# Layer norm, turn and split of the tokens of three batches moved into the latent attention; out weights in a two-quarter ring

**Profiler page.** One profiled execution on the slowest core, in us unless ns is written; L12 is line 12 of the kernel. 1 busy time (PEld: TensorE's weight loads), 2 busy tenths in 40 slices (PEclk: granted clock), 3 DMA queues, 4 the chain that ended last, 5 costly groups with the idle time before them and its releaser, 6 DMA issues. The chain is left out here.

```text
span 1308.5 us, 18883 instructions
## 1 busy us (share of the span) xinstructions
PE 1122.9 (86%) x5605; PEld 843.2 (64%) x5605; DVE 963.7 (74%) x1911; ACT 702.2 (54%) x1402; POOL 422.2 (32%) x390
## 2 busy tenths in 40 slices
PE   5557678888552789999999999999999999958998
PEld 2145444443131568888888888888888888747887
DVE  5889869999681477777777777767676777548886
ACT  4788876666331466565656565656565656312111
POOL 3542004545440244343434343434333334200000
PEclk9866778999765799999999999999999999969999
DMA  8556780000279863343342434331624331060001
GB/s 293 154 179 218 256 267 1 33 33 1 80 234 311 274 193 109 89 148 102 100 125 61 121 113 122 106 106 52 184 68 131 89 86 33 9 227 25 33 32 49
DMA packets 81275, 158.58 MB, mean 121 GB/s; under 512 B 9389, under 2 KB 37831, under 8 KB 80967
## 3 DMA queue, kind: packets, MB, share of 16 engines
q1 hardware_dynamic: 79463, 152.17, 37.8%
q0 software_dynamic: 1760, 5.77, 1.5%
HBM read 85.55 MB, written 38.81 MB: 95 GB/s over the span
## 5 line engine op out<-in xcount | busy, mean ns | idle before, releaser
L1327 POOL TENSOR_TENSOR l_prob<-l_prob,l_rinv 128x512 f32<-128x512 f32 x256 | 266.2, 1040 | 482.6 <-DVE l_rinv L1492 482.6
L1451 ACT ACTIVATE l_pT<-l_psp 128x512 fp32r<-128x512 f32 x256 | 153.3, 599 | 241.7 <-PE l_psp L1369 241.6
L1382 PE MATMUL l_psc<-l_pT,l_kv 128*128 128x512 f32 x768 | 242.5, 424 | 0.0
L1500 DVE TENSOR_REDUCE l_nmax<-l_pss 128x1 f32<-128x512 f32 x256 | 174.9, 683 | 64.0 <-PE l_pss L1362 59.7
L1504 DVE TENSOR_TENSOR l_pT<-l_psp,l_pT 128x512 fp32r<-128x512 f32 x256 | 176.6, 690 | 59.3 <-ACT l_pT L1451 58.8
L1399 PE MATMUL l_pso<-l_outw,l_cT 128*128 (+1 forms) x768 | 207.8, 394 | 3.1 <-DVE l_acc L1517 3.1
L1456 ACT ACTIVATE l_prob<-l_pss,l_nmax 128x512 f32<-128x512 f32 x256 | 175.3, 685 | 46.4 <-DVE l_nmax L1500 40.6
L1399 PEld LDWEIGHTS l_pso<-l_outw,l_cT 128*128 128x128 f32 x768 | 143.9, 188 | 38.1 <-DVE l_acc L1517 4.8
L1369 PE MATMUL l_psp<-ident,l_prob 128*128 128x128 f32 x1024 | 157.5, 277 | 10.4 <-POOL l_prob L1327 10.2
L1362 PE MATMUL l_pss<-l_kst,l_qst 128*128 128x512 f32 x512 | 161.7, 398 | 2.0 <-ACT l_prob L1456 1.2
L1369 PEld LDWEIGHTS l_psp<-ident,l_prob 128*128 128x128 f32 x1024 | 125.5, 141 | 56.0 <-POOL l_prob L1327 27.8
(11 more groups left out here) (196 smaller groups left out, 1804.5 us busy)
## 6 DMA issues: line engine op xcount, KB each, us to landing
l_kst<-l_kpair SPq DMA_DIRECT2D x128, 256.0 KB, 4.4
l_aw<-s_a SPq DMA_DIRECT2D x32, 512.0 KB, 3.3
s_b<-w_bparts SPq DMA_DIRECT2D x16, 512.0 KB, 3.9
s_xT<-p_xT SPq DMA_DIRECT2D x16, 512.0 KB, 5.9
l_xT<-s_xT SPq DMA_DIRECT2D x16, 512.0 KB, 7.2
l_outw<-s_b SPq DMA_DIRECT2D x16, 512.0 KB, 7.2
w_outweights<-in_head_weights SPq DMA_DIRECT2D x16, 320.0 KB, 4.8
w_midweights<-in_head_weights SPq DMA_DIRECT2D x16, 288.0 KB, 4.5
```

The costliest lines, as they stand in the source:

```text
L1327: pool.tensor_tensor(prob[:, j % 4, :], prob[:, j % 4, :], rinv[:, j % 4:j % 4 + 1].broadcast_to([P, S]), ALU.mult).then_inc(normed, 1)
L1382: ins = pe.matmul(ps_c[:, slot, :], kv[:, x, c, :], pT[:, slot, y, c, :], start=(c == 0 and m == 0), stop=(c == TPB - 1 and m == 2))
L1451: act.activation(pT[:, (at // 4) % 2, 0, :, (at % 4) * P:(at % 4 + 1) * P], ps_p[:, at % 2, :].rearrange("p (c n) -> p c n", n=P), ACT.Cop ...
L1500: dve.tensor_reduce(nmax[:, j % 4:j % 4 + 1], ps_s[:, j % 2, :], AX_X, ALU.max, negate=True).then_inc(max_done, 1)
```

**Starting point.**

| | before |
|---|---|
| time, median of 3 runs | 1312.48 us (1310.07 to 1314.14) |
| profiled execution: time / span | 1310.33 us / 1308.5 us |
| mean granted TensorE clock | 0.917 of full speed |
| busy share: TensorE, VectorE, ScalarE, GpSimd | 86%, 74%, 54%, 32% |
| moved by DMA | 158.58 MB, mean 121 GB/s |
| a tile's store `s_xT<-p_xT`, issue to landing | 512 KB, median 5.9 us, 16 times |
| tokens `l_xT<-s_xT` | 512 KB, median 7.2 us, 16 times |

**Reference program.**

```python
x = x + L0_xattn(ctx, ctx, masks, layernorm(x))
x = x + L0_ffn(layernorm(x))                       # quantized, gated
x = x + L1_xattn(layernorm(x), ctx)                # latent attention
x = x + L1_ffn(layernorm(x))                       # 32 routed experts

def L1_xattn(hidden_q, kv_c):
    q_big  = einsum("bshk,hkq->bshq", (hidden_q @ Wq.T).reshape(b, s, H, K), w_kc_q)
    kv_rope = kv_c * cos + rotate_half(kv_c) * sin
    q_r    = einsum("bshq,hqr->bhsr", q_big, W_qr)
    k_r    = einsum("bld,hdr->bhlr", kv_rope, W_kr)
    attn   = softmax(einsum("bhsr,bhlr->bhsl", q_r, k_r))
    ctx_c  = einsum("bhsl,bld->bhsd", attn, kv_rope)
    return einsum("bhsd,hkd->bshk", ctx_c, w_kc_kv).reshape(b, s, H * K) @ Wo.T
```

**Modification.** The preparing stage makes the four tiles of the first batch only, and after them the keys and values of all four batches, in two buffers each. The twelve tiles of batches 2 to 4 are made inside the latent attention, one batch ahead: in each iteration of 32 units, the first eight units make one tile and the next eight another (load of the raw tile, statistics in unit 1, power on GpSimd in 2, normalizing in 3, four transposes into the idle `l_psqk` in 5, ScalarE's copy in 6, VectorE's low part in 7), and the tile is stored to `s_xT` from one buffer. The out weights have two quarter buffers instead of four, and each quarter is loaded again in every batch. One more iteration is unrolled. Cut to its core:

```diff
@@ stage_prepare
-            for n in range(NT):
+            for n in range(TPB):
                 sp.wait_ge(x_lo, n + 1)
-                sp.dma_start(xT_dram[n // TPB][n % TPB]..., xT[:, n % 4]...).then_inc(xT_stored[n % 4], 16)
-                if n % TPB == 2:
-                    b = n // TPB
-                    ... kv[b], kvT[b] stored from one buffer
+                sp.dma_start(xT_dram[0][n]..., xT[:, n]...).then_inc(xT_stored, 16)
...
+            for b in range(B):
+                sp.wait_ge(kv_lo, b + 1)
+                sp.dma_start(scr["kv"][b], kvs[:, b % 2]...).then_inc(kv_stored[b % 2], 16)
+                sp.wait_ge(kvT_lo, b + 1)
+                sp.dma_start(scr["kvT"][b], kvTs[:, b % 2]...).then_inc(kvT_stored[b % 2], 16)
@@ stage_latent_attention
-        out_w = sb("l_outw", [P, H, 2, D], F32R)
+        out_w = sb("l_outw", [P, 2, QUAD, 2, D], F32R)
...
+        x_raw = sb("l_xraw", [P, 2, D])
+        xn = sb("l_xn", [P, D])
+        xT_next = sb("l_xTnext", [P, KC, 2, P], F32R)
...
-            with eng.Fori(1, ITERS - 1) as n:
+            with eng.Fori(1, ITERS - 2) as n:
...
+        def ahead(n, j):
+            if j >= 2 * 8 or (isinstance(n, int) and n >= ITERS - 2):
+                return None, None
+            return 2 * n + j // 8, j % 8
...
-            def load_out(q):
-                for h in range(QUAD * q, QUAD * (q + 1)):
-                    sp.dma_start(out_w[:, h]..., scr["b"][h]).then_inc(out_loaded[q], 16)
+            def load_out(q, used=None):
+                if used is not None:
+                    sp.wait_ge(out_mm, used)
+                for k in range(QUAD):
+                    sp.dma_start(out_w[:, q % 2, k]..., scr["b"][QUAD * q + k]).then_inc(out_loaded[q % 2], 16)
...
+            def load_next(b, t):
+                if not isinstance(b, int) or b or t >= 2:
+                    sp.wait_ge(x_normed, TPB * b + t - 1)
+                sp.dma_start(x_raw[:, t % 2, :], one(x2, b + 1)[t]).then_inc(x_loaded[t % 2], 16)
+            def store_next(b, t):
+                sp.wait_ge(x_lo, TPB * b + t + 1)
+                sp.dma_start(one(xT_tiles, b + 1)[t]..., xT_next[:]...).then_inc(x_stored, 16)
...  batch(b), at head pair p
-                    if first and p < H // QUAD:
+                    if not last and p % 4 < 2:
+                        load_next(b, p // 4 * 2 + p % 4)
+                    if not last and p % 4 >= 2:
+                        store_next(b, p // 4 * 2 + p % 4 - 2)
+                    if first and p < 2:
                         load_out(p)
+                    elif not first and p == 0:
+                        load_out(3, TPB * (4 * b - 1))
+                    elif not first and p in (2, 4):
+                        load_out(p // 2 - 1, TPB * (4 * b + p // 2 - 1))
+                    elif p == 6:
+                        load_out(2, TPB * (4 * b + 2))
                     if p == HP - 1 and not last:
-                        sp.wait_ge(q_mm, HP * (b + 1))
+                        sp.wait_ge(x_stored, 16 * TPB * (b + 1))
                         load_tokens(b + 1)
...  GpSimd, end of a unit
+                k, i = ahead(n, j)
+                if i == 2:
+                    pool.wait_ge(x_stats, 3 * k + 3)
+                    pool.tensor_tensor(x_rstd[:], var_eps[:], m_half[:], ALU.pow).then_inc(rstd_done, 1)
...  TensorE
-                        g = (QUAD * (q_index % (H // QUAD))) + k
-                        w = out_w[:, g, y, :] if isinstance(g, int) else out_w[:, bass.ds(g, 1), y, :]...
-                        ins = pe.matmul(ps_o[:], cT[...], w, ...)
+                        ins = pe.matmul(ps_o[:], cT[...], out_w[:, quad % 2, k, y, :], ...)
...  TensorE, end of a unit, ahead of keys()
+                if i == 5:
+                    pe.wait_ge(x_normed, k + 1)
+                    pe.wait_ge(q_lo, 2 * (4 * n + j // 8 + 1) + 2)
+                    for c in range(KC):
+                        ins = pe.transpose(ps_qk[:, c * P:(c + 1) * P], xn[:, c * P:(c + 1) * P], ident[:])
+                    ins.then_inc(x_turned, 1)
+                if i == 7:
+                    pe.wait_ge(x_lo, k + 1)
...  ScalarE, end of a unit
+                if i == 6:
+                    act.wait_ge(x_turned, k + 1)
+                    after(act, x_stored, 16 * k)
+                    act.activation(xT_next[:, :, 0, :], ps_qk[:]..., ACT.Copy).then_inc(x_hi, 1)
...  VectorE, after invert and ahead of the unit's maximum
+                if i == 7:
+                    dve.wait_ge(x_hi, k + 1)
+                    dve.tensor_tensor(xT_next[:, :, 1, :], ps_qk[:]..., xT_next[:, :, 0, :]..., ALU.subtract).then_inc(x_lo, 1)
...  VectorE, end of a unit
+                if i == 1:
+                    ... bn_stats, bn_aggr, var_eps of x_raw[:, j // 8, :]
+                if i == 3:
+                    dve.wait_ge(rstd_done, k + 1)
+                    after(dve, x_turned, k)
+                    dve.tensor_scalar(xn[:], x_raw[:, j // 8, :], mv[:, 0:1], x_rstd[:], ALU.subtract, ALU.mult).then_inc(x_normed, 1)
```

More of the change, by code:

```diff
@@ L962, in stage_prepare @@
         rot = sb("p_rot", [P, TPB, DC])
-        kvs = sb("p_kvs", [P, 2, TPB, DC], F32R)
-        kvTs = sb("p_kvTs", [P, 2, S], F32R)
+        kvs = sb("p_kvs", [P, 2, 2, TPB, DC], F32R)
+        kvTs = sb("p_kvTs", [P, 2, 2, S], F32R)
         kr_raw = sb("p_krraw", [P, HP, P])
@@ L973, in stage_prepare @@
         ps_t = ps("p_pst", [P, 2, 512])
-        ps_k = ps("p_psk", [P, 512])
+        ps_k = ps("p_psk", [P, 2, 512])
         rope_done = sem("p_rope_done")
@@ L981, in stage_prepare @@
         kvT_lo = sem("p_kvT_lo")
-        kv_stored = sem("p_kv_stored")
-        kvT_stored = sem("p_kvT_stored")
+        kv_stored = [sem(f"p_kv_stored{s}") for s in range(2)]
+        kvT_stored = [sem(f"p_kvT_stored{s}") for s in range(2)]
         kr_loaded = sem("p_kr_loaded")
@@ L994, in stage_prepare @@
         x_lo = sem("p_x_lo")
-        xT_stored = [sem(f"p_xT_stored{s}") for s in range(4)]
+        xT_stored = sem("p_xT_stored")
         block = ctx.enter_context(nc.Block())
@@ L1002, in _ @@
             sp.dma_start(kr_raw[:], d["kr_pairs"].rearrange("h p n -> p h n")).then_inc(kr_loaded, 16)
-            for n in range(NT):
+            for n in range(TPB):
                 sp.wait_ge(x_lo, n + 1)
-                sp.dma_start(xT_dram[n // TPB][n % TPB].rearrange("p c a n -> p (c a) n"),
-                             xT[:, n % 4].rearrange("p c a n -> p (c a) n").bitcast(F32)).then_inc(xT_stored[n % 4], 16)
-                if n % TPB == 2:
-                    b = n // TPB
[L1009 to L1013, removed]
+                sp.dma_start(xT_dram[0][n].rearrange("p c a n -> p (c a) n"),
+                             xT[:, n].rearrange("p c a n -> p (c a) n").bitcast(F32)).then_inc(xT_stored, 16)
+                if n == 1:
                     sp.wait_ge(kr_lo, 1)
                     sp.dma_start(scr["kr"].rearrange("h p n -> p h n"), kr[:].rearrange("p h a n -> p h (a n)").bitcast(F32)).then_inc(kr_stored, 16)
+            for b in range(B):
+                sp.wait_ge(kv_lo, b + 1)
+                sp.dma_start(scr["kv"][b], kvs[:, b % 2].rearrange("p a t c -> p (a t c)").bitcast(F32)).then_inc(kv_stored[b % 2], 16)
+                sp.wait_ge(kvT_lo, b + 1)
+                sp.dma_start(scr["kvT"][b], kvTs[:, b % 2].rearrange("p a l -> p (a l)").bitcast(F32)).then_inc(kvT_stored[b % 2], 16)
+            clear_stale(sp)
             sp.wait_ge(h_in["x_stored"], 16 * B)
-            sp.wait_ge(kv_stored, 16 * B)
-            sp.wait_ge(kvT_stored, 16 * B)
             sp.wait_ge(kr_stored, 16)
-            for s in range(4):
-                sp.wait_ge(xT_stored[s], 16 * (NT // 4))
-            clear_stale(sp)
+            sp.wait_ge(xT_stored, 16 * TPB)
+            for s in range(2):
+                sp.wait_ge(kv_stored[s], 16 * B // 2)
+                sp.wait_ge(kvT_stored[s], 16 * B // 2)
         @block.gpsimd
@@ L1027, in _ @@
             pool.memset(m_half[:], -0.5).then_inc(halves, 1)
+            pool.wait_ge(halves, 1)
+            pool.wait_ge(stats_done, 2 * TPB + 2)
+            pool.tensor_tensor(rstd[:, :TPB], var_eps[:, :TPB], m_half[:, :TPB], ALU.pow).then_inc(rstd_done, 1)
             pool.wait_ge(kv_loaded, 48)
@@ L1051, in _ @@
                 ins.then_inc(x_turned, 1)
[L1052 to L1058, removed]
+            for b in range(B):
+                pe.wait_ge(rope_done, 4 * b + 4)
+                after(pe, kvT_lo, b - 1)
+                for t in range(TPB):
+                    ins = pe.transpose(ps_k[:, b % 2, t * P:(t + 1) * P], kv[:, TPB * b + t, :], ident[:])
+                ins.then_inc(kv_turned, 1)
@@ L1060, in _ @@
         @block.scalar
         def _(act):
-            for n in range(NT):
+            for n in range(TPB):
                 act.wait_ge(x_turned, n + 1)
[L1064 to L1074, removed]
```

(108 more changed lines are left out.)

**Predicted.** It took the preparing stage as bound by its final stores and the attention by TensorE. The sum was 1312.5 - 24 (stage) + 8 (transposes) + 5 (holds) = 1301 us, range 1290 to 1314 us.

**Outcome.** Run time went down by 1.1%.

The changed kernel takes 1297.52 us (median of 4 runs, 1296.97 to 1298.78) against 1312.79 us before (4 runs): ratio 0.9891, 95% interval 0.9878 to 0.9904, so 15.3 us less. The profiled execution took 1297.83 us with a span of 1296.0 us; that of before, at 1310.33 us, is 2.5 us under its median, so the two spans differ by 12.5 us only.

A forecast was written before the change was run, and what follows sets the result against it.

The forecast's parts named there:

- The preparing stage: Bound by its final stores; 7 MiB left of 13 MiB, ending at 387 to 390 us, saving 23 to 26 us.
- GpSimd's rope: The other bound in the preparing stage, taken to end at 374.3 us, with the last landing near 384 us.
- Four transposes a tile: Attention, TensorE: 0.15 us each, 0.6 us a tile, 7 us in all, or 13 us by mean length; 8 taken.
- Holds: Attention: VectorE waits for ScalarE's tile copy, some 1.2 us, mostly taken by the lag; 0.4 us a tile, 5 us allowed.
- ScalarE's wait for the one store buffer: Attention: a second tile can wait for the first one's store, as there is one buffer; within the 5 us allowed.
- The out weights: Attention: loading them in each batch adds 24 MiB with DMA engines 0.37 busy, costing nothing.
- The other side: Attention: holds reach TensorE in full, about 2 us a tile, 24 us with transposes, so 1320 us; slower given 0.18.
- the two-unit lag of the pipeline: Attention: should take most of the holds on VectorE and ScalarE, leaving 0.4 us a tile.

The follow-up runs named there:

- the ring alone: Kernel before with only the out weights' two quarter buffers, loaded again in every batch; all sixteen tiles stay in the preparing stage: 1311.99 us, ratio 1.0006.

**Why the prediction was right.**

The prediction was 1301 us (1290 to 1314), the measured time 1297.5 us. The main cause of the 15.3 us is the preparing stage: it fell from 58.57 to 32.31 us, 26.3 us, because twelve stores of 512 KB and the making of the twelve tiles left it; the attention, which now makes the tiles, gave back 10.3 us (with the tiles left out of it the kernel took 1287.23 us).

**The preparing stage: "23 to 26 us saved, all of it on the path".** Measured 26.3 us. It was worked out from bytes: 7 MiB for 13 at the stage's own rate, with the end at 387 to 390 us (in place of 412.43 us that is 22 to 25 us sooner, not 23 to 26). The end came at 388.24 us, although the stage began 2.07 us later than in the trace of before. The bound it named is the right one, since with twelve 512 KB stores alone put back the stage took 54.75 us again and the kernel 1323.33 us, although VectorE had 15.7 us to do in place of 39; and the short stage still waits for its stores. What the prediction did not see is a second bound close behind. It held the stores against GpSimd's rope only, which ended at 379.24 us where 374.3 us was assumed and was not what the stage's end waited for; VectorE's work on sixteen tiles was 39 us of the 58.6. With the twelve stores alone left out of the kernel before, the stage shortened by 12.9 us and no more, and ended when VectorE had made its last low part. Neither half alone reaches the 26 us: the work alone (with the stage's new order and buffers) gives 3.8 us, the stores alone 12.9 us, both together 26.3 us. The prediction's sum came out since the change removes both; that the second bound went along was not in the working, so this part of the hit is luck.

**Four transposes a tile on a TensorE without idle time: "I take 8" us.** Mis-sized by more than a factor of two. Leaving out three of the four transposes saved 0.07 us each, so four cost 0.28 us a tile and 3.4 us in all, if the fourth costs what the others do. The 0.15 us that the prediction used is the busy time of overlapping records divided by their number, and the mean of 274 ns is how long one record lasts; neither is what one more costs the stream.

**Holds: "VectorE waits for it ahead of its next maximum"; 5 us in all.** The size was right by luck, the place was not. From 440 to 940 us, with eleven of the twelve tiles, VectorE never waited for ScalarE's copy of the tile (0.3 us at the first tile, ahead of that): its own low part of the context took up the time, and the copy was there. The wait is TensorE's, 0.5 us on average ahead of the next keys at each of the eleven tiles, 5.5 us. With the same work in another order, the tile's split ahead of the context's, this wait is gone, a tile costs 0.47 us in place of 0.90, and the kernel takes 1289.94 us. So 0.43 us of a tile's 0.90 was the order of the split, 0.28 us the turning (the two were not changed in one run, so that they add up is assumed), and the remaining 0.19 us was not taken apart. ScalarE's wait for the one store buffer, feared in the same place, did not occur: in the attention no wait of ScalarE for that store is in the trace.

**The out weights: "nothing".** Right. With the ring alone the kernel took 1311.99 us against 1312.3 us, with the DMA engines at 0.53 in place of 0.37 and TensorE at 100.00 of 100 us.

**The other side: 1320 us if 2 us a tile reached TensorE.** It was 0.90 us. VectorE's further work is 2.2 us a tile (statistics 0.69, aggregate, epsilon, normalizing 0.55, low part 0.67), and most of it did not reach TensorE. The prediction gave the two-unit lag of the pipeline as the reason; that fits, but no run changed the lag.

**What to carry to other kernels.**

A stage that ends with its stores can have an engine's work close behind them: take each bound away alone on paper before crediting a removal, and credit only down to the next bound. Work moved into a stage whose TensorE is full cost here what the stream grew by, plus a wait at one hand-over; look at who waits at the place where a shared PSUM tile is handed back, and put the split that frees it ahead of splits that have time. Transfers asked for well ahead of their use can be free where the DMA engines have room: here 24 MiB more, with the DMA share at 0.53 in place of 0.37, cost nothing that the runs could show.

**What the runs showed of the hardware.**

With the stream of TensorE full at granted clock 1.00 (2.4 GHz) but for a wait of 0.5 us a tile, each of three transposes of 128 x 128 fp32 left out of a tile saved 0.07 us, while the record of one is 272 ns long. The line of the changed kernel's transposes in the trace (shortest, median and longest in ns, first and last start in us):

```profile
L1445 PE MATMUL l_psqk<-ident,l_xn x48: 270/272/445, 425.3 to 893.0; 128*128 128x128 f32 x48
```

The Trainium skill, page "TensorE: Matmul & The Clock Gate", Part 4: PE-mode transpose, gives about 275 ns for a 128x128 bf16 transpose in one kernel's context. The fp32 records here are as long, but the time that one of them adds is a quarter of that.

The attention's start differs between the traces: its first eight units took 22.70 us before, 21.46 us after, and 19.35 us with the twelve stores left out of the kernel before. The granted clock goes with it. Windows from 28 to 40 us behind the attention's first DMA, of before and then of the run without the stores (stretch, length, busy us with instructions in brackets of PE, PEld, DVE, ACT and POOL, granted clock, DMA share, GB/s):

```profile
440.43:444.43 4.00, 3.65 (x21) 2.81 (x19) 2.11 (x4) 2.19 (x7) 1.04 (x1) 1.00 1.06 252
444.43:448.43 4.00, 1.41 (x5) 0.97 (x6) 3.21 (x8) 2.48 (x6) 1.08 (x2) 0.83 1.01 327
448.43:452.43 4.00, 4.00 (x14) 3.29 (x13) 1.99 (x4) 1.80 (x5) 2.04 (x2) 0.50 0.96 381
```

```profile
429.35:433.35 4.00, 3.70 (x21) 2.86 (x19) 2.18 (x5) 2.29 (x7) 1.04 (x1) 1.00 1.05 242
433.35:437.35 4.00, 1.35 (x7) 0.92 (x8) 3.21 (x8) 2.54 (x7) 1.04 (x1) 1.00 1.02 284
437.35:441.35 4.00, 4.00 (x23) 3.12 (x22) 3.12 (x7) 2.53 (x6) 2.73 (x3) 1.00 1.03 409
```

In both the clock has risen to 1.00 (2.4 GHz) in the first window, and in the second TensorE works little, 1.41 and 1.35 of 4 us. Then it falls back to 0.50 (1.2 GHz) in the first kernel, where TensorE has 14 matmuls in the third window, and stays at 1.00 in the other, which has 23. The changed kernel shows the fall too (0.63 in its third window); with the twelve stores put back into its preparing stage, the attention being the same, the clock stays at 1.00. What decides it was not tested, and each kernel has one trace only. The stages ahead vary as well: with the same code there, the preparing stage starts at 353.37 to 359.27 us in the eight traces. So some microseconds of a difference between two of these kernels can have nothing to do with their change.
